# A transformer block on one core: prologue with six weight halves, reordered first, middle and last steps, and identity products where TensorE waits

## The edit

- The q, k and v weights are split in six parts of 512 columns in place of two halves of q and whole k and v, each with a load and a semaphore of its own. The loads have another order: the rows of x first, then the modulation weights of attention, the six parts, and behind them the modulation weights of the MLP and of the gates, which lie in other buffers (gate2 and y_buf, x_res and gate1). Small loads 6 and 7 go out between the store of the gates and the wait for it.
- The modulation products of the MLP and of the gates move from the prologue into the first step, behind scores(1) and behind project_qk(0).
- TensorE multiplies the identity by itself at three places of the prologue: 3, 4 and 10 products of 128 x 128, into a PSUM bank that nothing reads until it is written again.
- The shift of step 0 is added on VectorE and not on GpSimd; in the first step GpSimd shifts the next rows ahead of normalising the probabilities.
- In the first step and in the last one, the high and low parts of h1 and h2 are made earlier on ScalarE and VectorE, and ln2_rows stands ahead of maxima in the last.
- In a middle step half of values(2) stands ahead of scores(1), and VectorE does two of the four groups of transposes of tile 1 ahead of att_low and two behind it (before: one and three).

The diff without unchanged lines and with the definition of the helper `modulation` on VectorE (moved within its block) left out:

```diff
@@ -127,11 +127,13 @@
-        wmod1, wmod2, wmod_g = (qk[:, i:i + 4, :].rearrange("p a b -> p (a b)").rearrange("p (c n) -> p c n", c=DC) for i in (0, 8, 12))
+        wmod1 = qk[:, 0:4, :].rearrange("p a b -> p (a b)").rearrange("p (c n) -> p c n", c=DC)
+        wmod2, wmod_g = [gate2, y_buf], [x_res, gate1]
         c_in = x2[0:BATCH, 0, :]
         silu_t = silu_flat.rearrange("p (c b) -> p c b", c=DC)
-        gates, gate_bias = y_buf[0:BATCH, :, :], xn2[0:BATCH, :, :]
+        gates = xn2[0:BATCH, :, :]
         stage_q, stage_k, stage_v = (ap.rearrange("p (c n) -> p c n", c=DC) for ap in (
@@ -179,11 +181,12 @@
-        PARTS = [(wqkv_hi[:, :, n:n + HALF], wqkv_lo[:, :, n:n + HALF], stage_q[:, :, n:n + HALF], stage_in[0], 16)
-                 for n in range(0, INNER, HALF)]
-        PARTS += [(wqkv_hi[:, :, n * INNER:(n + 1) * INNER], wqkv_lo[:, :, n * INNER:(n + 1) * INNER], stage, stage_in[n], 16)
-                  for n, stage in ((1, stage_k), (2, stage_v))]
-        Q_PARTS, K_PARTS, V_PARTS = 2, 3, 4
+        PARTS = []
+        for section, stage in enumerate((stage_q, stage_k, stage_v)):
+            for n in range(0, INNER, HALF):
+                cols = slice(section * INNER + n, section * INNER + n + HALF)
+                PARTS.append((wqkv_hi[:, :, cols], wqkv_lo[:, :, cols], stage[:, :, n:n + HALF], stage_in[len(PARTS)], 16))
+        V_PARTS = len(PARTS)
@@ -235,34 +238,40 @@
+            def load_section(i):
+                sp.dma_start(PARTS[i][2], wqkv_v[:, :, i * HALF:(i + 1) * HALF]).then_inc(stage_in[i], 16)
             load_x(0, Turn(1, 0))
+            sp.dma_start(wmod1, wmod_v[:, :, 0, 0:2, :].rearrange("p c s n -> p c (s n)")).then_inc(wmod1_in, 16)
+            load_section(0)
             sp.dma_start(bmod_col[:, :], b_mod.rearrange("(m p) -> p m", p=P),
                          allow_slow_non_contiguous=True).then_inc(bmod_in, 16)
-            wqkv_v = w_qkv.rearrange("(c p) n -> p c n", p=P)
-            sp.dma_start(stage_q, wqkv_v[:, :, 0:INNER]).then_inc(stage_in[0], 16)
-            sp.dma_start(wmod2, wmod_v[:, :, 1, 0:2, :].rearrange("p c s n -> p c (s n)")).then_inc(wmod2_in, 16)
-            sp.dma_start(stage_k, wqkv_v[:, :, INNER:2 * INNER]).then_inc(stage_in[1], 16)
-            for g in range(2):
-                sp.dma_start(wmod_g[:, :, g * DIM:(g + 1) * DIM], wmod_v[:, :, g, 2, :]).then_inc(gates_w_in, 16)
-            sp.dma_start(gate_bias, b_mod.rearrange("(g s n) -> g s n", g=2, s=3)[:, 2, :].partition_broadcast(BATCH)).then_inc(gates_w_in, 16)
-            sp.dma_start(stage_v, wqkv_v[:, :, 2 * INNER:]).then_inc(stage_in[2], 16)
+            for i in range(1, V_PARTS):
+                load_section(i)
             load_x(1, Turn(2, 1))
+            for c in range(DC):
+                sp.dma_start(wmod2[c][:, :, :], wmod_v[:, c, 1, 0:2, :]).then_inc(wmod2_in, 16)
+            for c in range(DC):
+                sp.dma_start(wmod_g[c][:, :, :], wmod_v[:, c, :, 2, :]).then_inc(gates_w_in, 16)
+            sp.dma_start(gates, b_mod.rearrange("(g s n) -> g s n", g=2, s=3)[:, 2, :].partition_broadcast(BATCH)).then_inc(gates_w_in, 16)
+            for i in range(3):
+                load_small(i)
             sp.dma_start(bout_bc[:, :], b_out.partition_broadcast(P)).then_inc(consts_in, 16)
                          allow_slow_non_contiguous=True).then_inc(consts_in, 16)
-            for i in range(3):
+            for i in range(3, 6):
                 load_small(i)
             sp.dma_start(gate_rows, gates).then_inc(stored, 16)
-            for i in range(3, 6):
+            for i in range(6, 8):
                 load_small(i)
...
             load_gate(gate2, 1, 0, gate2_in)
-            for i in range(6, SMALL):
+            for i in range(8, SMALL):
                 load_small(i)
@@ -321,17 +330,18 @@
-            def values(u, this):
+            def values(u, this, chunks=range(DC)):
                 t, n = divmod(u, 2)
-                bank = BANK[f"v{u}"]
-                hold(pe, *drained[bank])
+                bank, first, final = BANK[f"v{u}"], chunks[0] == 0, chunks[-1] == DC - 1
+                if first:
+                    hold(pe, *drained[bank])
                 if u == 0:
...
                                [(h1_hi[:, c, tok], h1_lo[:, c, tok], wqkv_hi[:, c, cols], wqkv_lo[:, c, cols])
-                                for c in range(DC)], v_done[u])
+                                for c in chunks], v_done[u] if final else None, first, final)
                 drained[bank] = (v_made[u], this.made)
@@ -436,6 +446,13 @@
+            def modulation(ps, w):
+                for m in range(2 * DC):
+                    for kc in range(DC):
+                        last = pe_mm(ps[:, m * BATCH:(m + 1) * BATCH], w[kc][:, m * P:(m + 1) * P], silu_t[:, kc, :],
+                                     kc == 0, kc == DC - 1)
+                last.then_inc(mod_ps, 1)
@@ -443,21 +460,29 @@
                 _, this, nxt = turns(pe, 0)
+                split(V_PARTS - 1)
+                values(0, this)
+                scores(0, this)
                 split(V_PARTS)
-                values(0, this)
-                pe.wait_ge(mod_made, 4)
-                scores(0, this)
                 values(1, this)
...
-                pe.wait_ge(gates_made, 1)
+                pe.wait_ge(wmod2_in, 16 * DC)
+                modulation(dense[BANK["ln2t"]][:, :, :].rearrange("p a b -> p (a b)"), [w[:, :, :].rearrange("p s n -> p (s n)") for w in wmod2])
+                drained[BANK["ln2t"]] = (mod_made, 4)
                 project_qk(0, nxt)
+                pe.wait_ge(gates_w_in, 16 * (DC + 1))
+                for kc in range(DC):
+                    last = pe_mm(av_ps[1][0:BATCH, :], silu_t[:, kc, :], wmod_g[kc][:, :, :].rearrange("p g n -> p (g n)"),
+                                 kc == 0, kc == DC - 1)
+                last.then_inc(mod_ps, 1)
                 project_qk(1, nxt)
                 transpose_probs(0, 1, this)
+                pe.wait_ge(gates_made, 1)
                 project_qk(2, nxt)
@@ -480,8 +505,9 @@
                 rows2_transposed(prev)
+                values(2, this, range(0, 1))
                 scores(1, this)
-                values(2, this)
+                values(2, this, range(1, 2))
                 values(3, this)
@@ -538,40 +564,30 @@
+            def keep_busy(n):
+                for _ in range(n):
+                    pe_mm(dense[DENSE - 1][:, 0, 0:P], ident[:, :], ident[:, :], True, True)
             pe.wait_ge(ident_made, 1)
+            keep_busy(3)
             pe.wait_ge(cond_in, 16)
...
-            def modulation(ps, w):
-                for m in range(2 * DC):
-                    for kc in range(DC):
-                        last = pe_mm(ps[:, m * BATCH:(m + 1) * BATCH], w[:, kc, m * P:(m + 1) * P], silu_t[:, kc, :],
-                                     kc == 0, kc == DC - 1)
-                last.then_inc(mod_ps, 1)
+            keep_busy(4)
             pe.wait_ge(wmod1_in, 16)
-            modulation(av_ps[0], wmod1)
+            modulation(av_ps[0], [wmod1[:, c, :] for c in range(DC)])
...
             rows1_transposed(first)
-            pe.wait_ge(wmod2_in, 16)
-            modulation(s_both[:, 1, :], wmod2)
-            for u in range(4):
-                if u % 2 == 0:
-                    split(1 + u // 2)
-                project_qk(u, first)
-            pe.wait_ge(gates_w_in, 48)
-            for kc in range(DC):
-                last = pe_mm(av_ps[1][0:BATCH, :], silu_t[:, kc, :], wmod_g[:, kc, :], kc == 0, kc == DC - 1)
-            last.then_inc(mod_ps, 1)
-            split(K_PARTS)
-            for u in (4, 5, 7, 6):
+            keep_busy(10)
+            for n, u in enumerate((0, 1, 2, 3, 4, 5, 7, 6)):
+                if n % 2 == 0:
+                    split(1 + n // 2)
                 project_qk(u, first)
@@ -643,9 +659,10 @@
+                act.wait_ge(v_done[3], this.made)
+                high_part(h1_hi, h1, h1_made, h1_hi_made, nxt.made)
                 take_v(3, this)
-                high_part(h1_hi, h1, h1_made, h1_hi_made, nxt.made)
                 exp(1, this)
@@ -708,8 +725,8 @@
                 exp(0, this)
+                high_part(h2_hi, h2, h2_made, h2_hi_made, prev.made)
                 take_v(2, this)
-                high_part(h2_hi, h2, h2_made, h2_hi_made, prev.made)
                 take_v(3, this)
@@ -743,15 +760,16 @@
-            for i in range(Q_PARTS):
-                split_high(i)
+            split_high(0)
+            split_high(1)
             high_part(h1_hi, h1, h1_made, h1_hi_made, 1)
-            split_high(Q_PARTS)
+            split_high(2)
+            split_high(3)
             take_qk(0, first)
             take_qk(1, first)
-            split_high(K_PARTS)
+            split_high(4)
             take_qk(2, first)
+            split_high(5)
             take_qk(3, first)
@@ -910,10 +933,18 @@
                 sums(0, this)
+                h1_low(nxt)
```

(54 more changed lines are left out.)

## The computation

```
B, T, DIM = 64, 64, 256; HEADS, DH = 16, 64; INNER = 1024; MLP = 1024      # float32
mod = silu(c) @ W_mod + b_mod                                                # (64, 1536)
sh_msa, sc_msa, g_msa, sh_mlp, sc_mlp, g_mlp = split(mod, 6)
h = layernorm(x) * (1 + sc_msa) + sh_msa
q, k, v = split(h @ W_qkv, 3)
attn = softmax(q @ k.T * DH ** -0.5)                                         # per batch and head
x = x + g_msa * ((attn @ v) @ W_out + b_out)
h = layernorm(x) * (1 + sc_mlp) + sh_mlp
x = x + g_mlp * (gelu(h @ W1 + b1) @ W2 + b2)
```

## Baseline

| | before |
|---|---|
| median of 3 runs | 701.39 us (701.35 to 702.01) |
| profiled execution, its own time | 700.35 us |
| its span in the trace | 698.6 us |
| TensorE busy | 666.0 us, 95% |
| VectorE busy | 523.7 us, 75% |
| ScalarE busy | 341.8 us, 49% |
| GpSimd busy | 266.1 us, 38% |
| mean granted TensorE clock | 0.994 |
| granted clock from 42.5 to 47.5 us, from 50 us on | 0.50, 1.00 |
| start of one q/k product to the next, 15.4 to 17.9 us | 0.21 us |
| the same from 18.1 us on | 0.12 us |

### Profiler output for the unedited kernel

How to read it: one execution, slowest core, us unless ns; L and a number is a source line. 1 busy time by engine, 2 the same in 40 slices (tenths; PEclk the granted TensorE clock), 3 DMA queues, 4 the chain that set the end, 5 groups by cost and what they waited for, 6 DMA issues and landing times.

```text
span 698.6 us, 20300 instructions
## 1 busy us (share of the span) xinstructions
PE 666.0 (95%) x8518; PEld 628.4 (90%) x8518; DVE 523.7 (75%) x1027; ACT 341.8 (49%) x569; POOL 266.1 (38%) x321
## 2 busy tenths in 40 slices
PE   6979999999999999999999999999999999999897
PEld 5879898989989898998989999898999989899696
DVE  4555978869697786969878696886869778695553
ACT  3545625537273462726447272553727346371543
POOL 2022525254352624524262452425345252443322
PEclk9989999999999999999999999999999999999999
DMA  8622102020110202001020100102001020100101
GB/s 272 179 67 62 47 1 76 0 75 0 30 45 0 75 0 68 7 30 45 0 75 0 48 27 15 60 0 75 0 30 45 0 75 0 60 0 30 32 1 47
DMA packets 30146, 29.70 MB, mean 43 GB/s; under 512 B 4784, under 2 KB 28272, under 8 KB 30128
## 3 DMA queue, kind: packets, MB, share of 16 engines
q1 hardware_dynamic: 30128, 29.44, 13.8%
HBM read 25.11 MB, written 4.33 MB: 42 GB/s over the span
## 4 chain that ended last, share of the span: by engine, by line
PE 53%; DVE 25%; POOL 10%; issue 6%; ACT 4%; DMA 1%; SPq 0%; POOLq 0%; DVEq 0%
PE dense L305 44%; DVE probs_t L862 10%; PE att L305 5%; DVE att_lo L870 5%; POOL rstd L1066 4%; PE scores L305 3%; POOL o_buf L1093 3%; DVE probs L782 3%; DVE row_max L778 3%; ACT att_hi L585 2%; POOL x L1095 2%; DVE o_buf L875 1%; POOL var L1064 1%; DMA qk<-in_L_cond_W_mod_dram 1%; DVE stats L792 1%
## 5 line engine op out<-in xcount | busy, mean ns | idle before, releaser
L862 DVE STREAM_TRANSPOSE probs_t<-probs 32x256 f32<-32x256 f32 x448 | 195.1, 436 | 6.8
L305 PE MATMUL dense<-h_hi,wqkv_hi 128*128 128x256 f32 x512 | 147.2, 288 | 4.0 <-DVE h_lo L835 4.0
L305 PE MATMUL dense<-h_lo,wqkv_hi 128*128 128x256 f32 x512 | 146.5, 286 | 0.0
L305 PE MATMUL dense<-h_hi,wqkv_lo 128*128 128x256 f32 x512 | 146.3, 286 | 0.0
L585 ACT ACTIVATE qk<-dense 128x512 f32<-128x512 f32 x128 | 74.4, 593 | 127.3 <-PE dense L305 127.3
L305 PEld LDWEIGHTS dense<-h_hi,wqkv_hi 128*128 128x128 f32 x512 | 99.9, 195 | 5.0 <-issue 4.9
L305 PEld LDWEIGHTS dense<-h_lo,wqkv_hi 128*128 128x128 f32 x512 | 99.9, 195 | 0.0
L305 PEld LDWEIGHTS dense<-h_hi,wqkv_lo 128*128 128x128 f32 x512 | 99.9, 195 | 0.0
L1093 POOL TENSOR_TENSOR y_buf<-y_buf,gate 128x256 f32<-128x256 f32 x31 | 22.7, 733 | 197.8 <-DVE y_buf L875 197.8
L585 ACT ACTIVATE att_hi<-att 128x512 fp32r<-128x512 f32 x64 | 34.8, 595 | 116.7 <-PE att L305 116.7
L870 DVE TENSOR_TENSOR att_lo<-att,att_hi 128x512 fp32r<-128x512 f32 x64 | 41.4, 686 | 52.9 <-ACT att_hi L585 52.9
(11 more groups left out here) (99 smaller groups left out, 1557.5 us busy)
## 6 DMA issues: line engine op xcount, KB each, us to landing
gate<-gate_rows SPq DMA_DIRECT2D x64, 128.0 KB, 3.0
x_ln<-in_x_dram SPq DMA_DIRECT2D x16, 256.0 KB, 3.0
x_res<-in_x_dram SPq DMA_DIRECT2D x16, 256.0 KB, 2.7
out_dram<-y_buf SPq DMA_DIRECT2D x15, 256.0 KB, 2.2
gelu<-in_L_cond_W_dram SPq DMA_DIRECT2D x5, 256.0 KB, 2.8
qk<-in_L_cond_W_mod_dram SPq DMA_DIRECT2D x2, 512.0 KB, 5.9
v<-in_L_cond_W_qkv_dram SPq DMA_DIRECT2D x1, 1024.0 KB, 7.6
probs<-in_L_cond_W_qkv_dram SPq DMA_DIRECT2D x1, 1024.0 KB, 8.5
```

What stands on the lines that cost most here:

```text
L305: return nc.tensor.matmul(ps, a, b, start=start, stop=stop)
L862: last = nc.vector.transpose(dst, src[part * BLOCK:(part + 1) * BLOCK, :, c:c + BLOCK])
```

## Timing with the edit

Faster: a run takes 2.7% less time than it did.

The changed kernel takes 682.28 us (median of four runs, 682.18 to 682.59), against 701.37 us before: 19.09 us less, ratio 0.9727, 95% interval 0.971 to 0.9743. The range held it, and the predicted 683.0 us is 0.7 us off.

What follows compares the result with a forecast made beforehand. TensorE, busy for 95% of the span, was taken as the bound. Prologue and first step 7.8 us, loop 11 and last step 0.7 made 19.5 us less; with 1 us given back, 683.0 us, range 678 to 691.

Steps and rivals of the forecast that it cites:

- Loop: 14 loop steps: filling the wait of scores and removing the wait of the second attend gives 11 us less.
- The filling of the wait before scores: Loop: half of one value product fills the wait of scores for VectorE, 8.1 us in 14 times.
- The transposes: Loop: the second attend's wait for transposes, 4.0 us in 14 times, goes, as VectorE does four more before att_lo.
- Start of the first q/k product: Prologue: start at about 13.4 us and not 15.40, 2.0 us less, by a VectorE shift and later modulation products.
- Pace of the first products: Prologue: with identity products the first twelve run at 0.12 us and not 0.21, 1.1 us less.
- Wait of 4.0 us and low clock of 2.6 us in the first step: First step: the shift ahead of the normalisation removes the 4.0 us wait for h_lo and the 2.6 us slow stretch.
- Moved MLP modulation products: First step: the sixteen products moved from the prologue come back at full pace, 1.9 us more.
- Last step: Last step: h2_lo no longer behind a maximum and a subtraction, but probabilities come later; 0.7 us less.
- Loads: First step: 1 us given back for new waits, as gates and six small weight loads start over 10 us later.

## Looking back

### Why the prediction was right, and where its terms missed

The main cause: TensorE bounds this kernel, and the change fills or removes two waits that stood on its path in every one of 14 loop steps (half of a value product goes ahead of the scores that wait for VectorE, and VectorE makes more of the transposes that attend reads before it turns to att_low). The loop's period fell from 41.30 to 40.58 us, 10.2 us in all, more than half of the 19.1 us. With the two loop changes alone in the kernel before, the time fell by 9.7 us (to 690.9 from 700.6 us). The second cause is the first step, where a wait of 4.0 us and a low clock behind it are gone. That the forecast of 683.0 us came within 0.7 us is in part luck: the start of the q/k products (1.1 us) and the loop (0.8 us) gave less than forecast, the loads (1 us) and the last step (0.6 us) were better, and these misses nearly cancel.

- **Loop, forecast 11 us, measured 10.2.** The mechanism was right, the division was not. The filling of the wait before scores was priced at nearly the whole of that wait, 8.1 us over 14 steps; with the half product put back behind scores alone the kernel took 687.3 us, 5.0 us more, 0.38 us a step. The step that failed: a wait was taken as worth its length. With the filling, TensorE's products that read VectorE's low parts h2_lo and h1_lo start 0.15 us behind them in every step; without it there were 0.55 us of slack before the first and only 0.42 before the second. The transposes were priced at their wait, 4.0 us; with one group of them ahead of att_low and three behind it again, and nothing else, the kernel took 687.1 us, 4.8 us more. That is more than the wait, as the profile counts it from the end of the product before: from start to start the gap there is 0.56 and not 0.21 us.
- **Start of the first q/k product, forecast 2.0 us earlier, measured 0.9.** The prediction let it follow the shift, now a VectorE addition, at once. The addition took 0.69 us, as estimated. But the attention modulation products began 0.7 us later (6.57 and not 5.86 us), as their load now stands behind that of x, and took 3.65 us as before; and in VectorE's queue a weight split of 1.22 us stands ahead of h_lo, which starts at 13.64 though ScalarE's h_hi was there at 13.25 us. These 0.7 and 0.4 us are the miss. h_lo was ready at 14.32 us and the product started 0.15 us behind it.
- **Pace of the first products, forecast 1.1 us, measured 1.3.** The 102 large products from the first q/k product to the first scores took 14.46 us before and take 13.13; of this 1.15 us are in the first twelve. Without the identity products sixteen ran 0.21 us apart, the 102 took 14.71 us, and the kernel took 684.2 us, 1.9 us more than the 682.3 with them (1.8 in the traces): 1.6 us are the pace, 0.5 us a weight load that came late in the first step, and 0.36 us went the other way as another load came early. The Trainium skill, "TensorE: Matmul & The Clock Gate", Part 1, says that throttled is the default state and that activity releases it; these traces agree, with products 0.21 us apart after a wait of 3.4 us in the kernel without them and 0.12 us apart behind them.
- **Wait of 4.0 us and low clock of 2.6 us in the first step, both gone, as forecast, but not by one edit.** The stretch from the first row maximum to that of step 1 is 2.58 us shorter although 3.8 us of products moved into it: 6.4 us against the forecast 6.6. The low clock was worth 2.5 us of them: from the first product behind the wait to the last 48 of the step it took 14.2 us before and takes 11.7 now, the gate products taken off. The prediction gave all this to GpSimd's shift standing ahead of its normalisation, which makes the h1 of step 1 early. The kernel before with that order alone still had a wait of 2.0 us, with the clock at 1.00, and took 3.94 us less in this stretch. The changed kernel with the late order (684.7 us, 2.4 us more) also had a wait of 2.0 us and, in the execution that was profiled, the clock at 1.00: the moved products alone halve the wait too. It takes both to close it: the moved MLP modulation products end at 36.51 us, h_lo at 36.48, and the q/k product starts at 36.62.
- **Moved MLP modulation products, 1.9 us, as forecast** (1.93 us at the full pace; 3.68 in the prologue). But they fill what the early h1 leaves of the wait: the sum took off the whole wait and added the products, and only the two together come out right.
- **Last step, forecast 0.7 us, measured 1.3.** The wait for h2_lo shrank from 2.8 to 1.0 us at most. That the edits of the last step give it was read from the two traces and not tried alone; two new waits of 0.6 us stand there.
- **Loads, 1 us given back, not needed here, but close.** ScalarE now waits 1.1 and 1.6 us for small weight loads in the first step, and the last weight split ends at 58.0 us (64.7 before); the loop starts on the same chain of additions, norms and maxima as it did. In three runs with the same loads the second wait was 2.0 to 2.3 us, a copy of a q/k result behind it on ScalarE came late, TensorE stood before the output product, and the stretch was 0.3 to 0.5 us longer.

What stays open: why the clock falls behind one wait and not behind another of the same length. A wait of 4.0 us had a fall behind it, waits of 2.0 us had none in two traces, and the one of 2.8 us in the last step had none in the kernel before and a fall in two others: to 0.66 over 5 us in the kernel before with h1 early alone, and to 0.73 over 5 us in the kernel before with the loop changes alone.

### What to carry to other kernels

Price a wait on the bound engine by its slack at the next place where it meets the same producer, and not by its length alone: find in the timeline how long after its inputs the following product starts, and take the smaller of the two as an estimate of what filling can give (here 0.42 us against a wait of 0.58; it gave 0.38). Read what a wait costs from start to start, as its stated length leaves out the overlap with the product before. Waits in a loop body of 0.3 to 0.6 us, too small to notice once, were worth more than a prologue rebuilt. Moving short independent work into the shadow of a wait is right when it ends as the awaited operand arrives, as the sixteen products did here, 0.03 us behind h_lo.

### What the runs showed of the hardware

VectorE's subtraction of 128 x 512 took 0.69 us alone and 2.29 us when it started 0.16 us after GpSimd's multiplication of 128 x 1024 (34.19 against 34.03 us in the changed kernel, and the same 0.16 us apart at 39.65 and 39.49 us in the kernel before with h1 early). In both it ended 0.55 us after GpSimd did, so it made little headway until then. In the prologue the same happens in either order. Before, VectorE's weight split started 0.10 us ahead of GpSimd's shift; it took 1.22 us and the shift 2.03. In the kernel before with h1 early GpSimd came first:

```profile
11.80 1.04 POOL L1087 TENSOR_TENSOR h<-h,mod_t 128x512 f32<-128x512 f32 x1 [2.95 <-DVE h L818]
11.97 1.95 DVE L904 TENSOR_TENSOR wqkv_lo<-v,wqkv_hi 128x1024 fp32r<-128x1024 f32 x1 [0.32 <-ACT wqkv_hi L744]
```

The Trainium skill, "SBUF — State Buffer", section "Who interferes with whom", says that a VectorE instruction with two SBUF inputs contends with a GpSimd instruction that reads SBUF, and that the order of issue decides which of the two is held up; these rows agree. In the first step it cost nothing, since TensorE was busy with the moved products for just as long.

The pace of the first 15 us is not the same in every execution. In one run with the same prologue as the changed kernel the sixteen attention modulation products took 2.22 us and not 3.65, and the first q/k product started at 13.39 and not 14.47 us. The granted clock reads 1.00 in the prologue even where products of 256 columns follow 0.21 us apart, the distance that they also have at a granted clock of 0.50 (1.2 GHz) from 42.67 us on in the kernel before, so in that stretch the distance of equal products is the better sign.
